# The second chunk's projections behind the block bias, with fewer identity products ahead, on TensorE

**Trace summary.** How to read it: one execution, slowest core, us unless ns; L and a number is a source line. 1 busy time by engine, 2 the same in 40 slices (tenths; PEclk the granted TensorE clock), 3 DMA queues, 4 the chain that set the end, 5 groups by cost and what they waited for, 6 DMA issues and landing times.

```text
span 901.0 us, 16543 instructions
## 1 busy us (share of the span) xinstructions
PE 776.2 (86%) x6047; PEld 440.6 (49%) x6047; DVE 670.3 (74%) x2157; ACT 454.7 (50%) x890; POOL 211.0 (23%) x241
## 2 busy tenths in 40 slices
PE   5787989999999999999999749948248869999997
PEld 5553435333343333334335649836245644775553
DVE  6895489999999999999931734344999999362665
ACT  1474631888888888888896107712212325132000
POOL 6843120011113113111311240071132244122000
PEclk9998975899999999999999669968656757889999
DMA  3520113321111111111130031110000000100000
GB/s 117 126 37 0 44 38 61 55 68 51 47 48 48 49 47 48 27 29 26 28 80 28 12 103 30 40 44 4 2 1 1 2 1 1 48 1 0 13 12 24
DMA packets 31873, 32.43 MB, mean 36 GB/s; under 512 B 9440, under 2 KB 23536, under 8 KB 31088
## 3 DMA queue, kind: packets, MB, share of 16 engines
q1 hardware_dynamic: 30256, 28.22, 12.7%
q0 software_dynamic: 1536, 3.15, 1.2%
HBM read 16.74 MB, written 5.37 MB: 25 GB/s over the span
## 4 chain that ended last, share of the span: by engine, by line
PE 62%; DVE 25%; ACT 4%; POOL 4%; issue 3%; DMA 2%; SPq 0%; ACTq 0%; DVEq 0%; POOLq 0%
PE banks L1635 14%; PE banks L1622 11%; PE banks L1521 7%; PE banks L1996 6%; DVE s_mq L1014 4%; DVE s_normed L1317 3%; DVE s_normed L1323 3%; PE banks L1537 3%; PE banks L1765 2%; PE banks L1774 2%; PE banks L1411 2%; DVE s_w_rwkv L1312 2%; DVE s_w_rwkv L1320 2%; DVE s_w_rwkv L1326 2%; POOL slots_in L514 2%
## 5 line engine op out<-in xcount | busy, mean ns | idle before, releaser
L1014 DVE TENSOR_REDUCE s_mq<-banks 128x1 f32<-128x512 f32 x512 | 314.2, 681 | 11.5 <-PE banks L1521 9.5
L746 ACT ACTIVATE s_probs<-banks 128x512 f32<-128x512 f32 x344 | 186.9, 596 | 47.7 <-PE banks L1622 29.6
L1521 PE MATMUL banks<-s_kstack,s_qmax 64*128 64x512 f32 x512 | 196.6, 475 | 5.1 <-DVE s_mq L1014 4.4
L1622 PE MATMUL banks<-s_qexp,s_kstack 64*128 64x512 f32 x512 | 186.7, 453 | 0.0
L1622 PEld LDWEIGHTS banks<-s_qexp,s_kstack 64*128 64x128 f32 x512 | 77.4, 187 | 102.0 <-ACT s_probs L746 59.2
L1635 PE MATMUL banks<-s_probs,s_vals 128*32 128x256 f32 x1376 | 110.6, 394 | 1.6 <-ACT s_scratch L722 0.4
L746 ACT ACTIVATE s_scratch<-banks 128x512 f32<-128x512 f32 x168 | 91.3, 596 | 13.7 <-PE banks L1622 4.9
L1537 PE MATMUL banks<-s_ident 128*128 128x128 f32 x422 | 64.9, 321 | 36.8 <-DMA s_vals<-slots_out,s_slot 13.5
L1521 PEld LDWEIGHTS banks<-s_kstack,s_qmax 64*128 64x128 f32 x512 | 80.7, 194 | 21.3 <-DVE s_mq L1014 17.3
L1537 PEld LDWEIGHTS banks<-s_ident 128*128 128x128 f32 x422 | 62.4, 235 | 40.4 <-issue 26.5
L1411 PE MATMUL banks<-s_ident,s_scratch 128*128 128x128 f32 x160 | 30.8, 346 | 47.8 <-POOL s_scratch L544 28.8
(11 more groups left out here) (294 smaller groups left out, 1228.7 us busy)
## 6 DMA issues: line engine op xcount, KB each, us to landing
s_scratch<-in_moe_w SPq DMA_DIRECT2D x16, 256.0 KB, 3.0
slots_in<-in_zrow SPq DMA_DIRECT2D x16, 92.0 KB
slots_out<-s_scratch SPq DMA_DIRECT2D x11, 128.0 KB, 1.8
s_scratch<-in_pe SPq DMA_DIRECT2D x1, 1024.0 KB, 5.0
s_kstack<-s_fill SPq DMA_DIRECT2D x2, 512.0 KB, 9.4
s_qmax<-s_qhi SPq DMA_DIRECT2D x16, 64.0 KB, 1.9
s_qmax<-s_qlo SPq DMA_DIRECT2D x32, 32.0 KB, 2.0
s_qmax<-s_qhi SPq DMA_DIRECT2D x32, 32.0 KB, 2.0
```

The costliest lines, as they stand in the source:

```text
L746: act.activation(prob(m)[:, h, :], ring(score_slot(u, k, h)), ACT.Exp, scale=HD ** -0.5).then_inc(s["ring_out"], 1)
L1014: dve.tensor_reduce(mq[:, u % 2, 2 * t + h, kq:kq + 1], mbank(m), AX.X, ALU.max).then_inc(s["mxr_done"], 1)
L1521: pe.matmul(mbank(m), QM[u % 2][head_rows(h), t * P:(t + 1) * P], KST[head_rows(h), u % PAIRS, kq * CT:(kq + 1) * CT], start=True, stop=Tr ...
L1622: pe.matmul(ring(r), KST[head_rows(h), u % PAIRS, k * P:(k + 1) * P], QE[u % 2][head_rows(h), :], start=True, stop=True, tile_position=(64 ...
```

**Starting point.**

- time, median of 3 runs: 904.42 us (902.59 to 905.0)
- the profiled execution: time, span: 902.81 us, 901.0 us
- mean granted clock of TensorE: 0.882 of full speed
- busy: TensorE, VectorE, ScalarE, GpSimd: 776.2 us, 670.3 us, 454.7 us, 211.0 us

**Reference program.**

```python
qkv = x @ w_qkv                                   # 8 heads of 16, windows of 64 tokens
local = einsum('bhwnd,bhwmd->bhwnm', q, k) * scale + local_bias[None, :, None]
q_mean = q.mean(axis=2)                           # mean over all windows
k_mean = k.mean(axis=2)
global_q = einsum('hgn,bhnd->bhgd', global_param, q_mean)
global_bias = (einsum('bhgd,bhmd->bhgm', global_q, k_mean) * scale).mean(axis=2)
scores = local + sigmoid(gate) * global_bias      # the block bias
thresh = top_k(scores, 44)[0][..., -1:]           # 44 of 64 are kept
attn = softmax(where(scores >= thresh, scores, -1e9))
out = einsum('bhwnm,bhwmd->bhwnd', attn, v) @ w_out + b_out
```

**Patch.** TensorE's order is changed from `tokens_over(0)`, `queries_keys(0)`, `window_scores(0)`, `tokens_over(1)`, `queries_keys(1)`, ... to one in which `window_scores(0)` follows `tokens_over(1)` and `queries_keys(1)` stands between the values of chunk 0 and those of chunk 1, behind the bias. The identity products ahead go from 12 to 6. ScalarE empties the banks in the same order, and the waits for the two banks are the same for chunk 1 as for the later chunks.

```diff
             tokens_out(0)
             qk_out(0)
             tokens_out(1)
-            qk_out(1)
             tokens_out(2)
...
             tokens_out(3)
             v_out(0)
+            qk_out(1)
             v_out(1)
...
                     if k < 2:
-                        if c == 1:
-                            pe.wait_ge(s["qk_ready"], k + 3)
+                        if c >= 1:
+                            pe.wait_ge(s["v1_ready"], 2 * (c - 1) + k + 1)
                         if c >= 2:
-                            pe.wait_ge(s["v1_ready"], 2 * (c - 1) + k + 1)
                             pe.wait_ge(s["pt_ready"], 4 * (c - 2) + 4)
...
                 if c == 0:
                     pe.wait_ge(s["bt_ready"], 1)
-                elif c == 1:
-                    pe.wait_ge(s["v1_ready"], 1)
                 else:
                     pe.wait_ge(s["qk_ready"], 4 * c + 3)
...
-                if c == 1:
-                    pe.wait_ge(s["v1_ready"], 2)
-                elif c >= 2:
+                if c >= 1:
                     pe.wait_ge(s["qk_ready"], 4 * c + 4)
...
             pe.wait_ge(emb_in[1], 2 * 16 * TPC)
-            busy(12)
+            busy(6)
             tokens_over(0)
             queries_keys(0)
+            tokens_over(1)
             window_scores(0)
-            tokens_over(1)
-            queries_keys(1)
             tokens_over(2)
             tokens_over(3)
             pe.wait_ge(s["xm_ready"], 1)
-            pe.wait_ge(s["qk_ready"], 8)
+            pe.wait_ge(s["qk_ready"], 4)
...
             window_values(0)
+            queries_keys(1)
             window_values(1)
             window_scores(1)
```

**Outcome.** Faster: a run takes 0.51% less time than it did.

The changed kernel took 898.99 us, the median of 10 runs (896.95 to 900.29), and the kernel before 903.8 us in 10 runs beside it (900.97 to 905.0): a ratio of 0.9949, with a 95% interval of 0.9936 to 0.9962. In a later measurement it took 899.27 us, the median of 6 runs, against 905.13 us in 13 runs beside it, a ratio of 0.9926 (0.9908 to 0.9945). So the change makes the kernel faster by 4.8 us in one measurement and 5.9 us in the other. The span of the profiled execution fell from 901.0 to 896.2 us.

A forecast was written before the change was run, and what follows sets the result against it. VectorE was taken to bound the kernel from the block bias to the last attention chunk. Of at most 7.0 us gained, a low TensorE clock takes back 1.5 to 3; net 4.6: 904.4 - 4.6 = 899.8 us, range 897.0 to 902.8.

The forecast's parts named there:

- The main cause: Second chunk's projections, 5.72 us on TensorE ahead of the last tokens' column sums, delay the block bias; moved behind it, bias comes earlier.
- That they cost nothing in their new place: Behind the bias, the projections' 5.7 us fall into time in which TensorE waits for VectorE's top-k, so they cost nothing.
- That the sums can start as soon as the last tokens are there: Last tokens' column sums on TensorE can start at about 615.5 us instead of 622.51, VectorE's first scores at about 621.3.
- The most that could be gained: Upper limit of the gain up to VectorE's first scores, from 628.34 to about 621.3 us: at most 7.0 us.
- What a low clock on the way to the bias takes back of the gain: Sums, means, identity products and bias may run at TensorE's low clock without the dense projections: 1.5 to 3 us more.
- That fewer identity products bring slack and no time by themselves: Six fewer identity products (2.7 us) start first tokens at 600.56 instead of 602.39 us; no time gained, bias awaits last tokens.
- The rival by which the kernel gets slower: Low clock through first projections, second tokens, scores; scores end near 620 us, bias 2.5 us later, about 907 us; slower 0.05.
- That everything behind shifts alike: VectorE is nearly without pause from the bias to the last attention chunk, so an earlier bias should shift nearly everything after.

**Why the prediction came out, and which steps of it did not.**

The forecast was 899.8 us, 4.6 us less than before, and the kernel took 898.99 us, 4.8 us less (5.9 us less in the second measurement). The direction and the main mechanism held: the second chunk's projections, 3.64 us at the high clock, no longer hold up the block bias. Several steps on the way did not hold, and that the sizes came out so near is partly luck. In the first pair of traces 3.4 of the 4.80 us came from the changed stage, which goes from the second chunk's data to VectorE's first scores, and 1.34 us from a clock that stayed high 500 us ahead of the change. In the second trace of the changed kernel the stage was 5.80 us shorter than before, and the stretch behind it 2.36 us longer.

**The main cause held.** The second chunk's projections stood between the first scores and the last tokens, on the one way by which the block bias comes about, and VectorE's top-k waits for that bias. With them moved behind it, the last chunk's column sums begin 1.45 us after their tokens are normalised (615.21 against 613.76), where it was 7.05 us (622.51 against 615.46). With the projections alone put back, the kernel took 902.56 us (a ratio to before of 0.9978, 0.9955 to 1.0) instead of 898.99 and 899.27 us (0.9949, 0.9936 to 0.9962, and 0.9926, 0.9908 to 0.9945), and the changed stage took 28.69 us instead of 27.85 and 25.45. With the projections alone moved, and the 12 products and the first scores as before, that stage was 4.3 us shorter than before, but the time only 1.8 us less (0.9980, 0.9965 to 0.9996). In two kernels whose clock was high from the second tokens on, the way from the last normalised token to the first scores was 10.80 us with the projections on it and 7.25 us without, 3.55 us, which is their own length at that clock (3.64 us); before, at a clock that was partly low, they took 5.72 us.

**That the first scores go behind the second tokens** has no term in the prediction. With 6 identity products and the projections in their old place, this step alone made the difference between 909.60 us (1.0054, 1.0035 to 1.0074) and 902.56 us (0.9978, 0.9955 to 1.0). With 12 products and the projections moved, nothing clear is seen of it: 901.84 us without it (0.9980, 0.9965 to 0.9996), and 901.56 and 900.23 us with it (0.9967, 0.9944 to 0.9991, and 0.9951, 0.9934 to 0.9969). So the gain of the whole change is not the projections' alone, and the three parts don't add up singly; by what the later scores save the rest of those 0.8% no trace shows.

**That they cost nothing in their new place** held: they ran from 625.73 for 3.80 us, and VectorE took the second chunk's scores at 655.37 us:

```profile
655.37 2.48 DVE L1300 SCALAR_TENSOR_TENSOR s_scratch<-banks,s_dec 128x512 f32<-128x512 f32 x4
```

That is 31.77 us behind the first chunk's, as in the kernel before (660.11 less 628.34).

**That the sums can start as soon as the last tokens are there** missed by 1.45 us. TensorE was still at the first scores, which ended about 613.7 us, and then had the third chunk's tokens to do. The most that could be gained, put at 7.0 us, was therefore 5.6 us in this trace.

**What a low clock on the way to the bias takes back of the gain,** put at 1.5 to 3 us, depends on the execution.
**That fewer identity products bring slack and no time by themselves** is wrong in the old order. Halved alone there, they made the kernel 4.5 us slower in four executions, 909.60 us against 905.13. One cost is seen in the rows: behind 6 products the first projections begin at the low level and take 6.2 to 6.6 us, in all six traces that have 6, and 3.80 us in all five that have 12. In the one trace of the halving alone these 2.5 us didn't make the stage longer: the second projections then took 3.80 us instead of 5.72, and the stage 30.37 us against 31.25. Whether the halving helps in the new order is open: with 12 products the new order took 901.56 and 900.23 us, with 6 it took 898.99 and 899.27 us. The difference is 2.6 us in one comparison and 1.0 us in the other, where the intervals overlap. The traces lean the same way, with the clock low on the way to the bias in both traces with 12 and high in two of three with 6. Where the halving alone loses its 4.5 us stays open: the traced execution was the fastest of four, and the other three had a lower mean granted clock, 0.869 to 0.875 against 0.879.

**The rival by which the kernel gets slower,** a low clock through the first projections, the second tokens and the scores, came about in its first third: the projections took 6.31 us, then the clock rose near 608 us, and the scores took 3.43 us and ended near 613.7, not 620 us.

**That everything behind shifts alike** held for 138 us and then not. From the first scores to VectorE's last masking every kernel with the scores ahead of the bias has the same times within 0.5 us. In the 35 us after that, in the last chunk's output, TensorE's clock falls at another moment from trace to trace. With the projections alone moved, the stage was 4.3 us shorter than before and 3.6 us were lost here in its trace; the kernel took 901.84 us, 1.8 us less than before. In the timeline of TensorE the output products in that kernel begin thus:

```profile
781.11 0.79 PE L1946 MATMUL banks<-s_w_l,s_scratch 128*128 128x128 f32 x2 [0.69 <-ACT s_scratch L854]
781.84 0.79 PE L1947 MATMUL banks<-s_rows,s_fill 1*128 1x128 f32 x2
782.56 0.80 PE L1946 MATMUL banks<-s_w_l,s_scratch 128*128 128x128 f32 x2
```

and in the first trace of the change:

```profile
779.70 0.49 PE L1946 MATMUL banks<-s_w_l,s_scratch 128*128 128x128 f32 x2 [0.69 <-ACT s_scratch L854]
780.12 0.48 PE L1947 MATMUL banks<-s_rows,s_fill 1*128 1x128 f32 x2
780.53 0.49 PE L1946 MATMUL banks<-s_w_l,s_scratch 128*128 128x128 f32 x2
```

These are the same products at the low level (granted clock 0.50 from 780 to 784 us) and at the high one (1.00 from 780 to 782). From the first scores to the end it took 272.60 us in one trace of the changed kernel and 275.02 us in another, so this belongs to executions. A theory that the moment of the first scores decides it was tried with a pure delay of 0.98 us in front of them: it expected 902 to 904 us and the kernel took 898.11 us. So it isn't borne out.

**What to carry to other kernels.**

Look for the one value that the bounding engine waits for (here the block bias), and list what stands in an in-order engine's queue ahead of its makers without feeding it; such work can go behind it if its own consumer is far off. In the stage the gain is about its length at the clock that it really had, here 3.55 us for 3.64 us of work where the clock was high; the whole kernel gained only 1.8 us when this was the only change. Identity products ahead of a stage have to be tried in the very order in which they will stand: the same halving cost 4.5 us in one order and nothing that could be seen in the other. A gain of 0.5% is not read from one pair of profiles: set the stage's own stretch apart, compare medians of many executions, and undo or apply each part of a change by itself.

**What the runs showed of the hardware that was not expected.**

Two executions of one kernel, with the same instructions, met TensorE's clock at different levels on the same way, 5.82 against 8.39 us; a third stretch, 500 us ahead of the change, took 5.40 us in one kernel's trace and 3.89 us in the other's. After a pause of 13.4 us ahead of the gathered data, work that began with 6 identity products and then had gaps of 0.60 and 0.69 us stayed at the low level for some 12 us: the granted clock was 0.50 from 595 to 608 us and 0.99 from 608 to 612. With 12 products and no gap ahead of the first sums, before, its mean was 0.73 from 600 to 605 us and 1.00 from there to 610.
